# Eight spare edge-row buffers instead of six, with the early gathers of GpSimd issued singly at six points of each step

## The chip, the cores and the metric

One core of one Trainium2 chip runs the whole kernel. The metric is the device time of one execution in microseconds (us), as a median over several executions. The profiler recorded one further execution; its rows are what the argument uses.

## The reference

One layer of a graph network, all in float32: 100,000 nodes with rows of 96 numbers, 25,000 edges sorted by `dst`, 64 attributes per edge.

```
h      = maximum(layernorm(x), 0)                       # 100000 x 96
concat = [h[src], h[dst], edge_attr]                    # 25000 x 256
gated  = sigmoid(concat @ W_e + b_e) * softplus(concat @ W_n + b_n)
out    = x + h + segment_sum(gated, dst) / clip(count(dst), 1)
```

Two accesses depend on indices: the row `x[src]` of each edge must be fetched from anywhere in `x`, and the sum of each node's edges must be added to that node's row of `out`.

## The kernel before, in words

The work is cut into 49 steps. In one step the kernel handles one chunk of 2,048 nodes (16 tiles of 128 rows) and one edge step of 512 edges (four tiles of 128). The stages of different chunks overlap: a DVE step `i` (it runs from -3 to 50) takes the statistics of node chunk `i+3` and of edge step `i`, and finishes the sums of edge step `i-3`. Its order is written out by hand in `step(i)` of each engine. In DVE's step: `newton` (which ends in `shift_done`), three tiles of the node norm (L829, L834, ending in `dve_norm_done`), `equality`, `message`, nine `node_stats` (L738), the one-hot row (L798, `onehot_done`), then a wait for `gathered` of edge step `i`, the node sums (L809) mixed with edge statistics (L858, ending in `stats_done`), and last `rows_to_write` (L752), which writes `final[m % 4]` for `m = i-3` and must first wait until the scatter of step `m-4` has landed.

TensorE picks the `dst` rows, transposes, multiplies by the weights and sums over equal `dst`; ScalarE computes the norms and activations and copies the picked columns (`pick_out`). SyncE issues the loads of node chunks and attributes and the stores of `node_out`.

GpSimd (POOL) issues all indexed transfers, in one fixed order. For each edge step there are four gathers (L413: 128 rows of `x` into one tile of an edge-row buffer) and four scatters (L439: 128 rows of `final` added to `out`). Each is an indirect DMA whose descriptors GpSimd generates itself, so each also takes GpSimd's time. `NS = 4` regular edge-row buffers and `SPARES = 6` spare ones are in use. The spare ones lie at the end of the long tile `dst_t` (the profile calls their writes `dst_t<-in_x,src_idx`), in columns that the picked rows reach only near the end; `spare_until` says up to which step each may be used. `EARLY = NS + SPARES` edge steps are gathered before the first scatter:

```
            look()
            for i in range(EARLY):
                if i >= NS:
                    pool.wait_ge(stats_done, i - NS + 2)
                gather(i)
            i = EARLY
            for j in range(STEPS):
                ...
                if i < gathers_before(j) and edge_reuse[i] <= j + 2:
                    scatter(j, beside=i)
```

`scatter(j, beside=i)` waits for `final_done` of step `j`, then issues four pairs of one gather for step `i` and one scatter for step `j`. `gathers_before(j)` is `min(49, EARLY + ceil(j * (49 - EARLY) / 42))`. `edge_reuse[i]` is the step that last used the buffer of step `i`; `edge_norm_done` of that step must have been reached.

Of the kernel before, what the change touches and what calls it, by code (L numbers as in the profile page):

```python
# [16 lines left out]
TB = 4  # L17
# [6 lines left out]
NS = 4  # L24
# [22 lines left out]
CELLS = 2 * BLOCKS + 1  # L47
LINE = 4 * BLOCKS
LOWS = 3
SPARES = 6  # L50
EARLY = NS + SPARES
SPARE_COL = 23040
LOOK = 4 * P
assert STEPS * TB == TILES and STEPS * CHUNK >= NODES > (STEPS - 1) * CHUNK and LOOK - P > REACH

# [1 line left out]
def build(nc, x, edge_attr, w_e, b_e, w_n, b_n, heads, dst_pad, next_pad, dst_cols, next_cols, src_cols, attr_pairs,  # L57
          out, count_table, low_pad):
    ctx = ExitStack()
    with ctx:  # L60
        def sb(name, shape, dt=FP32):
            return ctx.enter_context(nc.sbuf_tensor(name, shape, dt))
# [4 lines left out]
        def sem(name):  # L67
            return ctx.enter_context(nc.semaphore(name))

        def sems(name, n=NS):  # L70
            return [sem(f"{name}{u}") for u in range(n)]
# [31 lines left out]
        def room(columns, dt=FP32):  # L103
# [18 lines left out]

        assert room_at[0] <= SPARE_COL
        node_x = [sb(f"node_x{u}", [P, R, D]) for u in range(NS)]
        node_out = [sb(f"node_out{u}", [P, R, D]) for u in range(NS)]
        edge_x = [sb(f"edge_x{u}", [P, TB, D]) for u in range(NS)]
        edge_x += [dst_t[:, SPARE_COL + v * TB * D:SPARE_COL + (v + 1) * TB * D].rearrange("p (t d) -> p t d", t=TB)
                   for v in range(SPARES)]
        attr_t = [sb(f"attr_t{u}", [P, TB // 2, P]) for u in range(NS)]
# [77 lines left out]
        low_loaded = sems("low_loaded", LOWS)  # L207
        gathered = sems("gathered", NS + SPARES)
        node_stored = sems("node_stored")
        scattered = sems("scattered", FINALS)  # L210
        stats_done = sem("stats_done")
# [8 lines left out]
        shift_done = sem("shift_done")  # L220
        edge_norm_done = sem("edge_norm_done")
        dve_part_done = sem("dve_part_done")
        dve_norm_done = sem("dve_norm_done")
        node_norm_done = sem("node_norm_done")
        node_sum_done = sem("node_sum_done")
        onehot_done = sem("onehot_done")
        pick_done = sem("pick_done")
        pick_out = sem("pick_out")
# [48 lines left out]
        def spare_until(v):  # L277

            first_half = (SPARE_COL + v * TB * D - BEYOND - REACH) * 2 // GROUP + 1
            return first_half // 2 - 3  # L280

        edge_buffer, edge_reuse, edge_count, user = [], [], [], [-1] * (NS + SPARES)
        for i in range(STEPS):
            free = [b for b in range(NS + SPARES) if b < NS or i <= spare_until(b - NS)]
            b = min(free, key=lambda b: (user[b], b))
# [5 lines left out]
        def edge_rows(i):  # L291
            return edge_x[edge_buffer[i]]
# [19 lines left out]
        def wait(eng, semaphore, value):  # L312
            if value > 0:
                eng.wait_ge(semaphore, value)
# [78 lines left out]
        def _(pool):  # L393
# [11 lines left out]
            def look():  # L405
                pool.wait_ge(first_tile_done, 1)
                pool.sem_inc(pool_go, 1)
                nc.gpsimd.indirect_dma_start(out=look_i, out_offset=None, in_=dst_pad,
                                             in_offset=bass.IndirectOffsetOnAxis(ap=first_tile_i[:, :], axis=0)
                                             ).then_inc(look_loaded, 16)  # L410

            def gather_tile(i, t):
                nc.gpsimd.indirect_dma_start(  # L413
                    out=edge_rows(i)[:, t, :], out_offset=None, in_=x,
                    in_offset=bass.IndirectOffsetOnAxis(ap=src_idx[:, i * TB + t:i * TB + t + 1], axis=0),
                ).then_inc(gathered[edge_buffer[i]], 16)

            def gather(i):
                if i == 0:
                    pool.wait_ge(src_cols_loaded, 16)  # L420
                wait(pool, edge_norm_done, edge_reuse[i] + 1)
                pool.sem_inc(pool_go, 1)
                for t in range(TB):
                    gather_tile(i, t)

            def scatter(j, beside=None):
# [9 lines left out]
                for t in range(TB):  # L436
                    if beside is not None:
# [3 lines left out]
                        out_offset=bass.IndirectOffsetOnAxis(ap=scatter_idx[:, j * TB + t:j * TB + t + 1], axis=0),  # L441
                        bounds_check=NODES - 1, oob_is_err=False, compute_op=ALU.add).then_inc(scattered[j % FINALS], 16)

            look()
            for i in range(EARLY):
                if i >= NS:
                    pool.wait_ge(stats_done, i - NS + 2)
                gather(i)
            i = EARLY
            for j in range(STEPS):  # L450
                while i + 1 < gathers_before(j) and edge_reuse[i + 1] <= j + 2:
# [689 lines left out]
```

## Time and profile before

| what | value |
|---|---|
| median of 3 executions | 689.71 us (689.63 to 690.84) |
| profiled execution, own time | 692.9 us |
| span of its engines' work | 691.1 us |
| busy share PE / weight loads / DVE / ACT / POOL | 76% / 73% / 81% / 73% / 75% |
| mean granted TensorE clock | 0.879 |
| moved by DMA | 119.68 MB, mean 173 GB/s |

A busy share is the time in which the profile shows an instruction running on the engine, divided by the span. Time in which an engine's queue decodes, waits or prepares an issue isn't busy time. The record of an indirect DMA on POOL is the generation of its descriptors, not the transfer.

### The profile page before, as it was taken

To read this page: it belongs to the slowest core of one execution; us is meant where nothing else is said; L and a number is where in the kernel's file an instruction comes from. 1 tells how busy PE (TensorE), PEld (TensorE's weight loads), DVE (VectorE), ACT (ScalarE), POOL (GpSimd) and SP (SyncE) were. 2 spreads that over 40 slices of the span, in tenths; PEclk is the share of its full clock that TensorE was granted. 3 is DMA by queue.
4 is the path that set the end of the run, shared out by engine and by line. 5 is a ranking of instruction groups with operands and counts; after the bars stand their busy time and mean duration, and the time that the engine had idled before them with its cause. 6 is when DMAs were issued, how large, how long until landed. Compare 5 with 4: busy or idle time off the path is not lost.

```text
span 691.1 us, 15181 instructions
## 1 busy us (share of the span) xinstructions
PE 527.5 (76%) x3726; PEld 501.3 (73%) x3726; DVE 563.1 (81%) x2565; ACT 507.0 (73%) x1281; POOL 521.5 (75%) x404
## 2 busy tenths in 40 slices
PE   0057888899979898889997987987898988966700
PEld 0056778788879797788987987976888978866600
DVE  7579989999999999999988889797788888863400
ACT  2066988998989899988977878797877787954200
POOL 5443268888888888888888888888888888888883
PEclk9999999998999999997979798798768797997655
DMA  8556779888888979798977979878768867654331
GB/s 201 121 127 166 217 168 238 190 221 201 211 215 200 233 183 245 177 247 187 227 183 165 214 167 209 187 171 195 192 145 195 212 153 181 125 120 64 38 25 11
DMA packets 259848, 119.68 MB, mean 173 GB/s; under 512 B 236596, under 2 KB 250292, under 8 KB 259764
## 3 DMA queue, kind: packets, MB, share of 16 engines
q1 hardware_dynamic: 211380, 84.44, 47.7%
q0 software_dynamic: 34576, 18.40, 19.6%
q10 hardware_dynamic: 13808, 15.87, 7.7%
q8 instruction: 34, 0.56, 0.3%
q14 instruction: 50, 0.41, 0.2%
HBM read 71.75 MB, written 48.07 MB: 173 GB/s over the span
## 4 chain that ended last, share of the span: by engine, by line
DVE 28%; POOL 28%; issue 15%; ACT 13%; PE 9%; DMA 2%; ACTq 2%; another core or an unknown queue 1%; POOLq 0%; DVEq 0%; SPq 0%
POOL out L439 19%; DVE stats L738 7%; ACT node_out L509 7%; DVE node_out L809 6%; PE pick_ps L1005 6%; POOL edge_x L413 5%; POOL dst_t L413 3%; DVE stats L858 2%; DVE final L752 2%; DVE node_out L829 2%; ACTq L339 1%; DMA dst_t<-in_x,src_idx 1%; ACT src_h L540 1%; DVE onehot L798 1%
## 5 line engine op out<-in xcount | busy, mean ns | idle before, releaser
L439 POOL DMA_INDIRECT out<-final,scatter_idx x196 | 314.1, 1603 | 59.8 <-issue 59.8
L509 ACT ACTIVATE node_out<-node_x,shift,rstd 128x96 f32<-128x96 f32 x637 | 261.2, 456 | 29.3 <-issue 29.1
L1005 PE MATMUL pick_ps<-onehot,node_out 128*96 x1568 | 177.6, 276 | 103.0 <-ACT node_out L509 94.1
L1005 PEld LDWEIGHTS pick_ps<-onehot,node_out 128*96 128x96 f32 x1568 | 171.0, 191 | 115.1 <-issue 114.6
L738 DVE BATCH_NORM_STATS2 stats<-node_x 128x6 f32<-128x96 f32 x784 | 159.8, 247 | 0.1
L809 DVE TENSOR_TENSOR node_out<-node_out,node_x 128x192 f32<-128x192 f32 x392 | 132.8, 341 | 32.5 <-DMA edge_x<-in_x,src_idx 13.9
L413 POOL DMA_INDIRECT dst_t<-in_x,src_idx x100 | 104.8, 1048 | 64.1 <-issue 27.5
L413 POOL DMA_INDIRECT edge_x<-in_x,src_idx x96 | 100.2, 1044 | 30.6 <-issue 29.3
L1060 PE MATMUL z_ps<-w_src,src_t 97*128 97x192 f32 x392 | 106.8, 356 | 5.1 <-issue 4.3
L1061 PE MATMUL z_ps<-w_dst,dst_t 96*128 96x192 f32 x392 | 101.1, 340 | 0.0
L1062 PE MATMUL z_ps<-w_attr,attr_t 128*128 128x192 f32 x392 | 99.2, 335 | 0.0
L1017 PE MATMUL sums_ps<-messages,same 128*128 128x97 f32 x392 | 89.3, 314 | 4.5 <-DVE messages L760 3.7
L1018 PE MATMUL sums_ps<-messages,same_prev 128*128 128x97 f32 x392 | 87.9, 311 | 0.4 <-issue 0.4
L1060 PEld LDWEIGHTS z_ps<-w_src,src_t 97*128 97x128 f32 x392 | 69.7, 204 | 12.7 <-issue 11.2
L515 ACT ACTIVATE log_var<-var 128x20 f32<-128x20 f32 x52 | 11.4, 219 | 87.4 <-DVE var L881 75.3
L1017 PEld LDWEIGHTS sums_ps<-messages,same 128*128 128x128 f32 x392 | 71.5, 227 | 4.2 <-DVE messages L760 3.9
L1061 PEld LDWEIGHTS z_ps<-w_dst,dst_t 96*128 96x128 f32 x392 | 74.3, 202 | 0.0
L1062 PEld LDWEIGHTS z_ps<-w_attr,attr_t 128*128 128x128 f32 x392 | 72.9, 199 | 0.0
L1018 PEld LDWEIGHTS sums_ps<-messages,same_prev 128*128 128x128 f32 x392 | 71.5, 227 | 1.1 <-issue 1.1
L1046 PE MATMUL trans_ps<-ident,src_h 128*96 128x128 f32 x196 | 38.1, 328 | 14.7 <-issue 7.1
L528 ACT ACTIVATE dst_t<-pick_ps 96x336 f32 x98 | 42.9, 437 | 2.7 <-PE pick_ps L1005 2.5
L829 DVE TENSOR_SCALAR node_out<-node_x,rstd,shift 128x96 f32<-128x96 f32 x147 | 40.7, 345 | 1.8
(98 smaller groups left out, 655.4 us busy)
## 6 DMA issues: line engine op xcount, KB each, us to landing
node_x<-in_x SPq DMA_DIRECT2D x48, 768.0 KB
out<-node_out SPq DMA_DIRECT2D x48, 768.0 KB
dst_across<-in_dst_rows ACTq DMA_DIRECT2D x49, 256.0 KB
attr_t<-in_attr_pairs SPq DMA_DIRECT2D x49, 128.0 KB
out<-final,scatter_idx POOLq DMA_INDIRECT x196
low_across<-low_pad ACTq DMA_DIRECT2D x44, 64.0 KB
dst_t<-in_x,src_idx POOLq DMA_INDIRECT x100
edge_x<-in_x,src_idx POOLq DMA_INDIRECT x96
```

Source lines behind the costliest of these rows:

```text
L413: nc.gpsimd.indirect_dma_start(out=edge_rows(i)[:, t, :], out_offset=None, in_=x, in_offset=bass.IndirectOffsetOnAxis(ap=src_idx[:, i * TB ...
L439: nc.gpsimd.indirect_dma_start(out=out, in_=final[j % FINALS][:, t, :], in_offset=None, out_offset=bass.IndirectOffsetOnAxis(ap=scatter_id ...
L509: last = nc.scalar.activation(node_out[n % NS][:, r, :], node_x[n % NS][:, r, :], ACT.Relu, bias=shift[us][:, c:c + 1], scale=rstd[us][:, ...
L738: last = nc.vector.bn_stats(stats[:, TB + r, :], node_x[c % NS][:, r, :])
L809: return nc.vector.tensor_tensor(node_out[d % NS][:, lo:hi, :], node_out[d % NS][:, lo:hi, :], node_x[d % NS][:, lo:hi, :], ALU.add)
L829: last = nc.vector.tensor_scalar(node_out[n % NS][:, r, :], node_x[n % NS][:, r, :], rstd[k % NS][:, s:s + 1], shift[k % NS][:, s:s + 1], ...
L1005: last = nc.tensor.matmul(pick_ps[h][0:D, bass.ds(to[b], WINDOW)], node_out[d % NS][:, h * BLOCKS + b, :], onehot[:, bass.ds(of[b], WINDOW ...
L1017: nc.tensor.matmul(sum_ps[:, t, :], same[:, t, :], cur, start=True, stop=False)
L1018: last = nc.tensor.matmul(sum_ps[:, t, :], same_prev[:, t, :], prev, start=False, stop=True)
L1060: nc.tensor.matmul(z, src_t[0:D + 1, t, :], w_src[0:D + 1, :], start=True, stop=False)
L1061: nc.tensor.matmul(z, dst_t[0:D, e:e + P], w_dst[0:D, :], start=False, stop=False)
L1062: last = nc.tensor.matmul(z, attr_t[k % NS][:, t // 2, :], w_attr[t % 2][:, :], start=False, stop=True)
```

## The change

`SPARES` becomes 8, and the spare buffers begin 768 columns further to the left. `EARLY` is therefore 12. The first 4 edge steps are gathered in one run, as before. The 32 gathers of steps 4 to 11 are issued one by one. Ahead of gather number `q` (0 to 31) GpSimd waits for a point of DVE's step `s - 2`, with `s = q // 6`: the statistics of the step before are done, the shift is done, DVE's part of the node norm is done, the one-hot row is done, and ScalarE has copied the first and the second half of the picked columns. `gathers_before` follows from `EARLY`, and so do the buffers' numbers.

```
-SPARES = 6
+SPARES = 8
 EARLY = NS + SPARES
-SPARE_COL = 23040
+SPARE_COL = 22272
...
+            def early_point(q):
+
+                s, point = divmod(q, 6)
+                if point == 0:
+                    pool.wait_ge(stats_done, s + 1)
+                elif point == 1:
+                    pool.wait_ge(shift_done, s + 1)
+                elif point == 2:
+                    pool.wait_ge(dve_norm_done, s + 1)
+                elif point == 3:
+                    pool.wait_ge(onehot_done, s + 2)
+                else:
+                    wait(pool, pick_out, 2 * (s - 1) + point - 3)
+
             look()
-            for i in range(EARLY):
-                if i >= NS:
-                    pool.wait_ge(stats_done, i - NS + 2)
+            for i in range(NS):
                 gather(i)
+            for i in range(NS, EARLY):
+                for t in range(TB):
+                    early_point((i - NS) * TB + t)
+                    gather_tile(i, t)
```

## Rows read from the trace of the kernel before

**Rows 1.** The page, part 1: busy time, share of the span, instructions.
```profile
span 691.1 us, 15181 instructions
...
PE 527.5 (76%) x3726; PEld 501.3 (73%) x3726; DVE 563.1 (81%) x2565; ACT 507.0 (73%) x1281; POOL 521.5 (75%) x404
```

**Rows 2.** One stretch by windows: length, POOL busy (instructions), clock, DMA share.
```profile
102.30:682.10 579.80, 473.70 (x348) 0.87 0.78 177
```

**Rows 3.** POOL's waits from 102.3 on: total us, times, longest.
```profile
POOL out L439 <- issue: 58.5, 192, 0.3
POOL edge_x L413 <- issue: 24.5, 76, 1.6
```

**Rows 4.** Timeline of POOL, early: start, us, instruction, idle before.
```profile
27.49 0.95 POOL L413 DMA_INDIRECT edge_x<-in_x,src_idx  x1 [0.31 <-issue]
34.74 0.95 POOL L413 DMA_INDIRECT dst_t<-in_x,src_idx  x1 [6.30 <-DVE stats L738]
...
76.28 0.95 POOL L413 DMA_INDIRECT dst_t<-in_x,src_idx  x1 [5.66 <-DVE stats L858]
...
87.85 0.95 POOL L413 DMA_INDIRECT dst_t<-in_x,src_idx  x1 [6.76 <-DVE stats L858]
...
91.62 1.24 POOL L413 DMA_INDIRECT dst_t<-in_x,src_idx  x1 [0.30 <-issue]
93.17 1.69 POOL L439 DMA_INDIRECT out<-final,scatter_idx  x1 [0.30 <-issue]
...
102.30 1.02 POOL L413 DMA_INDIRECT edge_x<-in_x,src_idx  x1 [1.57 <-issue]
```

**Rows 5.** Timeline of POOL, later: where scatters stand alone, and the end.
```profile
273.25 1.94 POOL L439 DMA_INDIRECT out<-final,scatter_idx  x1 [0.30 <-issue]
...
281.07 1.02 POOL L413 DMA_INDIRECT edge_x<-in_x,src_idx  x1 [0.30 <-issue]
...
451.24 1.70 POOL L439 DMA_INDIRECT out<-final,scatter_idx  x1 [0.31 <-issue]
...
458.93 1.12 POOL L413 DMA_INDIRECT dst_t<-in_x,src_idx  x1 [0.30 <-issue]
...
629.56 1.56 POOL L439 DMA_INDIRECT out<-final,scatter_idx  x1 [0.30 <-issue]
...
680.28 1.55 POOL L439 DMA_INDIRECT out<-final,scatter_idx  x1 [0.30 <-issue]
```

**Rows 6.** Timeline of DVE: a shift, one stall, and `final` of steps 0, 1, 21, 48.
```profile
78.82 0.16 DVE L791 SCALAR_TENSOR_TENSOR shift<-mean,rstd 128x20 f32<-128x20 f32 x1
...
87.61 0.55 DVE L752 TENSOR_TENSOR final<-sums_ps,inv_count 128x384 f32<-128x384 f32 x1
...
96.71 0.36 DVE L809 TENSOR_TENSOR node_out<-node_out,node_x 128x192 f32<-128x192 f32 x1 [1.93 <-remote]
...
100.89 0.55 DVE L752 TENSOR_TENSOR final<-sums_ps,inv_count 128x384 f32<-128x384 f32 x1
...
326.09 0.55 DVE L752 TENSOR_TENSOR final<-sums_ps,inv_count 128x384 f32<-128x384 f32 x1
...
655.74 0.56 DVE L752 TENSOR_TENSOR final<-sums_ps,inv_count 128x384 f32<-128x384 f32 x1
```

**Rows 7.** DVE's waits for POOL's transfers, whole span: total us, times, longest.
```profile
DVE node_out L809 <- DMA edge_x<-in_x,src_idx: 13.9, 5, 5.6
...
DVE node_out L809 <- DMA dst_t<-in_x,src_idx: 11.6, 5, 3.1
DVE final L752 <- DMA out<-final,scatter_idx: 11.3, 6, 3.8
...
DVE stats L858 <- DMA edge_x<-in_x,src_idx: 6.3, 1, 6.3
```

**Rows 8.** All gathers by the tile written: ns min/median/max, first and last start.
```profile
L413 POOL DMA_INDIRECT dst_t<-in_x,src_idx x100: 951/1017/1531, 34.7 to 573.7; - x100
L413 POOL DMA_INDIRECT edge_x<-in_x,src_idx x96: 951/1017/1310, 8.6 to 626.4; - x96
```

## The prediction

> **What bounds the kernel now.** I read the page's busy shares first. No engine looks like a bound: DVE has 81%, POOL only 75% [rows 1]. An average over stages hides the answer, so I went to the chain of waits. Its later part consists almost only of POOL's own instructions, one behind the other. Then POOL's timeline, looking for its last gap. The first scatter starts at 93.17 us, and before the gathers at 102.30 POOL idles 1.57 us [rows 4]. After that the idle time ahead of every instruction is 0.30 or 0.31 us, down to the last scatter at 680.28 [rows 5]. The windows view proves it by a sum: from 102.30 to 682.10 POOL has 348 instructions with 473.70 us of busy time in a stretch of 579.80 [rows 2]. The missing 106.10 us are 348 times 0.305 us. That is the constant cost of one more issue, since no wait in this stretch lasts longer [rows 3] (its 1.6 is the gap at 102.30). So "issue" here is no idle time, and POOL is saturated for 84% of the span. Whatever is behind it has slack.
>
> The other engines confirm it from their side. DVE writes `final` of step 1 at 100.89 and of step 21 at 326.09 [rows 6]: (326.09 - 100.89) / 20 = 11.26 us for a step. A POOL step with four gathers and four scatters takes longer, as worked out below. So POOL falls behind until DVE must wait for it, and it does: 13.9 + 11.6 + 11.3 + 6.3 = 43.1 us [rows 7].
>
> **What POOL's steps cost.** The 49 scatter steps of before, by the formula of `gathers_before` with EARLY = 10: steps 0, 14, 28 and 42 to 48 carry no gathers, the other 39 do. Steps 1 to 13 run from 102.30 to 273.25 [rows 4, 5]: 170.95 / 13 = 13.15 us each. Steps 15 to 27 run from 281.07 to 451.24 [rows 5]: 13.09. Steps 29 to 41 run from 458.93 to 629.56 [rows 5]: 13.13. I take 13.12. A step without gathers takes 281.07 - 273.25 = 7.82 and 458.93 - 451.24 = 7.69 [rows 5], mean 7.75. The last seven, from 629.56 to 682.10 at 1.86 for each scatter, take 52.5. The total is 39 x 13.12 + 2 x 7.75 + 52.5 = 579.7, which meets the 579.80 of [rows 2].
>
> **Part 1, two more steps gathered early.** With EARLY = 12 the same formula leaves steps 0, 9, 17, 26, 34 and 42 to 48 without gathers, and 37 steps with them. From scatter step 1 on: 37 x 13.12 + 4 x 7.75 + 52.5 = 568.9. That is 10.7 us less. The same from the other side: eight gathers with at least 0.95 us each [rows 8] and 0.305 of issue are 10.0 us, and with 1.10 each 11.2. So this term lies between 10.0 and 11.2, and I take 10.7.
>
> None of it should come back as a wait. By `edge_reuse`, each gather of the new schedule goes into a buffer whose last user is at least one step behind the scatter beside it. That user's norm on ScalarE is long past, as DVE and ScalarE work several steps ahead of POOL's scatters. The lead of the gathers over the scatters is 11 steps at first and shrinks to 7, the same 7 as before, so DVE isn't starved either.
>
> **Part 2, eight more gathers in the early stretch.** They need POOL time before the first scatter, and there is some. POOL idles 6.30 us ahead of 34.74 and again 6.76 ahead of 87.85 [rows 4], and ahead of each of the four bursts between as much as the 5.66 ahead of 76.28 (5.45 at the least). So the eight gathers cost nothing as long as this idle time covers them. If it didn't, they would cost their 10.7 us again and the change would be worth nothing.
>
> **Part 3, the points.** The last two early gathers wait for `stats_done` at 6 and `shift_done` at 6. The first released the burst that began at 76.28 [rows 4]. The second is the shift, written by 78.98 [rows 6]. POOL starts 0.86 us after an event (`final` of step 1 written at 101.44, gather at 102.30 [rows 4, 6]) and needs 1.25 for the gather, so its early work ends at about 81. Before, it ended with the burst from 87.85 to 92.86 [rows 4], and the first scatter at 93.17 had been held up by it, as `final` of step 0 was written by 88.16 [rows 6]. After, the first scatter can start at about 89.0. This 4.2 us is not gained: four scatters later, at about 96.6, POOL must wait for `final` of step 1, which is written at 101.44 [rows 6], and starts its second scatter step 0.86 later, at 102.30 as before. What counts is whether that moment moves. The 32 single waits are hidden in the same idle time. They issue no DMA besides the gathers, and nothing on SP's or ACT's queue moves. Queued behind each wait on POOL are only the next gathers, the first of which (edge step 4) DVE needs near 96.7 us [rows 6], while by its point it is issued near 29 us.
>
> Both bounds of that moment. Late: a step of DVE now has up to six gathers beside it where it had four. The five steps with bursts last (87.85 - 34.74) / 5 = 10.6 us [rows 4]; the steps with eight POOL instructions beside them last 11.26 [rows 6]. Nearest by rows is something between, so at most 5 early steps x about 1 us = 5 us; since the later steps also carry edge work that the early ones lack, most of this isn't POOL's doing, and I take 0. Early: DVE stalls 1.93 us ahead of 96.71 [rows 6] for a reason the trace doesn't name; it begins at 94.78, 1.6 us after POOL's first scatter. If the earlier scatters take that stall away, 2 us more are won.
>
> Here a rule of the Trainium skill speaks against the change. SBUF — State Buffer, section "Who interferes with whom", says that VectorE in a two-port mode and GpSimd exclude each other for a whole instruction, and elsewhere on the page that a GpSimd DMA then took 3.1 us in place of 0.62. Points right behind the shift put a gather beside exactly such VectorE instructions (`tensor_scalar` at L829 and L834). By that ratio a gather of 0.95 would take 4.75, and the sum is the third rival below. The trace has such neighbours now, all along the saturated stretch, and shows gathers of 0.95 to 1.53 us, median 1.02 [rows 8].
>
> **The sum.** 10.7 + 0 + 0 = 10.7 us. The profiled execution would have 692.9 - 10.7 = 682.2 us (span 680.4). Its own time lies 3.2 above the median of the plain executions, 689.7. I take the same saving there: 679.0 us.
>
> **The rivals.** What a measurement of this kernel can tell from no change is 0.2%, 1.4 us.
>
> First, the early steps stretch, by up to 5 us, and the second scatter step starts that much later: 689.7 - 10.7 + 5 = 684 us at worst. Against it: DVE and ScalarE steps next to a saturated POOL are hardly longer. Chance 8%. Its mirror is the vanished stall, 677 us, chance 7%.
>
> Second, another engine becomes the bound and keeps most of the gain. For it: DVE's busy share is the highest, 81% [rows 1]. Against it: at 11.26 us a step, `final` of step 48 could be written at 100.89 + 47 x 11.26 = 630.1. It was written at 655.74 [rows 6], and POOL needs it only at its last scatter step, some 7.5 us before 682.1, which becomes 664 us after the change. The 34 us between are three times what is taken out. It would decide from a DVE step of 12.0 us ((664 - 100.89) / 47). The time would lie between 686 and 690. Chance 3%.
>
> Third, the other side: the gathers at the points are stretched by what runs on DVE, and POOL comes late to its first scatter. From 28.8 us (1.3 after the gather of 27.49 [rows 4]) 32 gathers have to be made. The second scatter step moves as soon as the first starts after 94.4, and the change is a loss when it starts after 105.1, so from (105 - 28.8) / 32 = 2.4 us per gather on. By the page's ratio, 5.05 us with the issue, it would start near 190, 96 us too late: 689.7 + 85 = 775 us. The rows say 1.25 to 1.83 with the issue [rows 8], the highest still under the threshold. Chance 2%.
>
> Fourth, the change doesn't take effect: POOL's saturated steps lengthen by what was taken out, since the same transfers crowd the DMA queues otherwise. The three stretches of 13 steps differ by only 0.06 us a step while DVE goes from running ahead to waiting, so POOL's pace doesn't depend on its surroundings. 689.7 us, chance 2%.
>
> **How the numbers follow.** The forecast, 679.0, has 78%; its own range is 677.5 to 680.5, from the 10.0 to 11.2 of the gathers and a microsecond for the start. The whole range reaches to the vanished stall with 11.2 and one more microsecond of scatter, 676.0, and to most of the stretched early steps, 683.0. Faster by over 0.2% are the forecast, the first rival with its mirror and most of the second: 95%. Same 3%, slower 2%.
>
> **What the profile after would show.** 48 gathers ahead of the first scatter; that one near 89 us; a gap of about 5 us ahead of the second step, which starts near 102.3; from there 340 POOL instructions with 0.30 us between them and nothing longer; steps 9, 17, 26 and 34 as four scatters in a row; the last scatter ending near 671; DVE's waits for POOL down from 43 to some 32 us. The prediction is wrong if the second step starts elsewhere than 100 to 105 us, if a gap over 0.3 us appears in POOL's row after it, or if early gathers last over 2 us.

## The result and the profile after

The changed kernel took 684.42 us (median of 10 executions, 683.34 to 687.43), the kernel before 690.08 us beside it (10 executions). The ratio is 0.9921, 95% interval 0.9901 to 0.9942: faster by 5.5 us, about half of what was forecast, and outside the range. A second series gave 687.36 us (10 executions), ratio 0.9952, interval 0.9935 to 0.9970. So two series of one kernel lie 2.9 us apart, and smaller differences between kernels of different series are not told apart here.

First, the windows view of POOL's saturated stretch in the kernel after, from its second scatter step to its last scatter (length, busy time, instructions, clock, DMA share, GB/s). It answers [rows 2].

```profile
104.28:674.62 570.34, 466.93 (x340) 0.89 0.79 179
```

There are 340 instructions instead of 348, and 466.93 + 340 x 0.304 is again the whole length. The stretch is 570.34 us long. That of before ended with its last scatter at 680.28 + 1.55 = 681.83 [rows 5] and was 579.5 long: 9.2 less now, where 10.7 was forecast. But it starts at 104.28, not at 102.30 [rows 4]. The timeline of POOL (start, us, instruction, idle time before) shows what lies ahead:

```profile
27.10 0.95 POOL L413 DMA_INDIRECT edge_x<-in_x,src_idx  x1 [0.30 <-issue]
28.36 0.95 POOL L413 DMA_INDIRECT dst_t<-in_x,src_idx  x1 [0.30 <-issue]
...
34.65 0.96 POOL L413 DMA_INDIRECT dst_t<-in_x,src_idx  x1 [0.30 <-issue]
39.78 0.95 POOL L413 DMA_INDIRECT dst_t<-in_x,src_idx  x1 [4.18 <-remote]
...
83.80 0.95 POOL L413 DMA_INDIRECT dst_t<-in_x,src_idx  x1 [0.31 <-issue]
93.39 1.62 POOL L439 DMA_INDIRECT out<-final,scatter_idx  x1 [8.64 <-DVE final L768]
...
104.28 1.02 POOL L413 DMA_INDIRECT edge_x<-in_x,src_idx  x1 [3.28 <-issue]
...
673.07 1.55 POOL L439 DMA_INDIRECT out<-final,scatter_idx  x1 [0.30 <-issue]
```

Early POOL has time to spare: it idles 8.64 us ahead of its first scatter and 3.28 ahead of the second step. It isn't late. It waits for DVE's `final`, and that is late. In the kernel before the first burst ended at 28.44 and POOL was idle until 34.74 [rows 4]. Now the six gathers from 28.36 to 35.61 follow the 16 of the burst without a gap. DVE's timeline beside them:

```profile
25.78 0.63 DVE L754 BATCH_NORM_STATS2 stats<-node_x 128x6 f32<-128x96 f32 x2
26.86 0.26 DVE L754 BATCH_NORM_STATS2 stats<-node_x 128x6 f32<-128x96 f32 x1 [0.45 <-issue]
...
31.80 0.26 DVE L754 BATCH_NORM_STATS2 stats<-node_x 128x6 f32<-128x96 f32 x1 [1.71 <-issue]
33.22 0.26 DVE L754 BATCH_NORM_STATS2 stats<-node_x 128x6 f32<-128x96 f32 x1 [1.15 <-issue]
...
37.41 0.26 DVE L754 BATCH_NORM_STATS2 stats<-node_x 128x6 f32<-128x96 f32 x1 [0.44 <-issue]
39.55 0.19 DVE L883 TENSOR_TENSOR half_diff<-stats 128x20 f32<-128x20 f32 x1 [1.88 <-remote]
```

In the kernel before the same 13 statistics are one row of its timeline:

```profile
31.77 2.16 DVE L738 BATCH_NORM_STATS2 stats<-node_x 128x6 f32<-128x96 f32 x13
```

2.2 us have become 13.8 (25.78 to 39.55). No instruction is longer to speak of: one takes 0.26, and 0.24 to 0.25 in the kernel before. It is the issue between them that takes 0.45, 1.14 or 1.71 us more. ScalarE's logarithm of the variances of step -2 follows this chain, and from here on I use its start as the mark of the early stretch: before, then after.

```profile
34.82 0.22 ACT L515 ACTIVATE log_var<-var 128x20 f32<-128x20 f32 x1 [17.89 <-DVE var L881]
```
```profile
40.47 0.22 ACT L531 ACTIVATE log_var<-var 128x20 f32<-128x20 f32 x1 [23.72 <-DVE var L897]
```

5.65 us are lost there. A part came back: `final` of step 0 is 4.25 us late (91.86 against 87.61 [rows 6]), that of step 1 only 1.98 (102.87 against 100.89), since the unexplained stall ahead of 96.71 [rows 6] is gone. The account of the two profiled executions: 9.2 us less in the saturated stretch, 2.0 later at its start, 0.7 more behind the last scatter (10.0 against 9.3), together 6.5 less of span (691.1 to 684.6).

The kernel before has such stalls too, but I had read past them: DVE waited 2.57, 1.13, 2.54 and 1.80 us between 20.8 and 30.4, beside the second half of its burst of 16 gathers.

### The profile page after: what moved, and what is told of

It is laid out like the page before. It is cut to its first block, busy times and chain, and to the rows that moved or that the text cites. A ratio compares the mean times of both kernels' runs of the same rounds, so it can differ in the third digit from the quotient of the medians.

```text
span 684.6 us, 15173 instructions
## 1 busy us (share of the span) xinstructions
PE 510.6 (75%) x3726; PEld 482.4 (70%) x3726; DVE 563.4 (82%) x2565; ACT 507.0 (74%) x1281; POOL 522.0 (76%) x404
## 4 chain that ended last, share of the span: by engine, by line
POOL 43%; DVE 25%; issue 16%; PE 8%; DMA 4%; ACT 2%; SPq 1%; POOLq 1%; DVEq 0%; another core or an unknown queue 0%; ACTq 0%
POOL out L439 28%; POOL edge_x L413 7%; POOL dst_t L413 7%; DVE stats L754 6%; DVE node_out L825 5%; PE pick_ps L1021 5%; DMA dst_t<-in_x,src_idx 2%; DVE stats L874 2%; DVE node_out L845 2%; DVE final L768 2%; ACT node_out L525 1%; DVE onehot L814 1%; DMA node_x<-in_x 1%; DVE dst_t L683 1%; DMA out<-final,scatter_idx 1%
## 5 line engine op out<-in xcount | busy, mean ns | idle before, releaser
L1021 PE MATMUL pick_ps<-onehot,node_out 128*96 x1568 | 174.7, 273 | 112.8 <-ACT node_out L525 111.6
L1021 PEld LDWEIGHTS pick_ps<-onehot,node_out 128*96 128x96 f32 x1568 | 167.8, 188 | 124.7 <-issue 124.4
L413 POOL DMA_INDIRECT dst_t<-in_x,src_idx x116 | 121.1, 1044 | 51.7 <-issue 30.0
L413 POOL DMA_INDIRECT edge_x<-in_x,src_idx x80 | 83.5, 1043 | 27.4 <-issue 27.1
L1077 PE MATMUL z_ps<-w_dst,dst_t 96*128 96x192 f32 x392 | 98.4, 332 | 0.0
L1033 PE MATMUL sums_ps<-messages,same 128*128 128x97 f32 x392 | 84.7, 301 | 3.8 <-DVE messages L776 3.8
L1034 PE MATMUL sums_ps<-messages,same_prev 128*128 128x97 f32 x392 | 83.3, 298 | 0.0
L1033 PEld LDWEIGHTS sums_ps<-messages,same 128*128 128x128 f32 x392 | 66.9, 214 | 4.0 <-DVE messages L776 4.0
L1034 PEld LDWEIGHTS sums_ps<-messages,same_prev 128*128 128x128 f32 x392 | 67.0, 214 | 0.0
L556 ACT ACTIVATE src_h<-dst_t,shift,rstd 128x96 f32<-128x96 f32 x116 | 44.3, 452 | 0.0
```

The source lines that it names most:

```text
L413: nc.gpsimd.indirect_dma_start(out=edge_rows(i)[:, t, :], out_offset=None, in_=x, in_offset=bass.IndirectOffsetOnAxis(ap=src_idx[:, i * TB ...
L556: last = nc.scalar.activation(src_h[k % 2][:, t, :], edge_rows(k)[:, t, :], ACT.Relu, bias=shift[u][:, t:t + 1], scale=rstd[u][:, t:t + 1])
L1021: last = nc.tensor.matmul(pick_ps[h][0:D, bass.ds(to[b], WINDOW)], node_out[d % NS][:, h * BLOCKS + b, :], onehot[:, bass.ds(of[b], WINDOW ...
L1033: nc.tensor.matmul(sum_ps[:, t, :], same[:, t, :], cur, start=True, stop=False)
L1034: last = nc.tensor.matmul(sum_ps[:, t, :], same_prev[:, t, :], prev, start=False, stop=True)
L1077: nc.tensor.matmul(z, dst_t[0:D, e:e + P], w_dst[0:D, :], start=False, stop=False)
```

## The experiments

All are compared in one table. "Log" is the start of ScalarE's logarithm of step -2, "final 0" that of DVE's `final` of step 0, both from the one profile of the kernel. Ratios are against the kernel before run beside it.

| kernel | spares | early gathers | log | final 0 | median us (runs) | ratio, 95% |
|---|---|---|---|---|---|---|
| before | 6 | 16, pause, bursts of 4 | 34.82 | 87.61 | 690.08 (10) | 1 |
| b_again | 6 | the same | 33.74 | 85.36 | 687.75 (1) | |
| after | 8 | 22, then 6 a step | 40.47 | 91.86 | 684.42 (10) | 0.9901 to 0.9942 |
| a_again | 8 | the same | 41.04 | 92.77 | 687.36 (10) | 0.9935 to 0.9970 |
| c_pause | 8 | 16, pause, 12 in step -1 | 33.08 | 94.44 | 686.33 (11) | 0.9925 to 0.9972 |
| d_before_burst | 6 | 22, then bursts of 4 | 40.66 | 93.02 | 698.24 (4) | 1.0096 to 1.0151 |
| six_8first | 6 | 8, pause, 7 a step | 27.18 | 82.55 | 686.32 (7) | 0.9933 to 0.9965 |
| eight_8first | 8 | 8, pause, 8 a step | 26.93 | 91.64 | 684.72 (6) | 0.9902 to 0.9947 |
| eight_12first | 8 | 12, pause, 8 a step | 26.90 | 90.20 | 684.98 (6) | 0.9921 to 0.9983 |
| small_burst | 6 | 16 + 6 of 128 rows x 32 bytes | 40.94 | 93.61 | 699.01 (1) | |
| slim_burst | 6 | 16 + 6 of 16 rows x 32 bytes | 38.06 | 94.64 | 699.47 (1) | |
| memsets | 6 | 16, then 12 memsets | 32.49 | 84.55 | 687.66 (1) | |
| beside_first | 8 | as after | 36.98 | 91.81 | 681.49 (6) | 0.9861 to 0.9922 |
| eight_spread | 8 | 12, pause, 7 a step | 26.70 | 83.49 | 676.51 (6) | 0.9775 to 0.9838 |
| seven_spread | 7 | 8, pause, 7 a step | 26.20 | 80.12 | 680.49 (6) | 0.9844 to 0.9907 |
| paced_burst | 6 | 16 with memsets between | 27.40 | 83.21 | 687.57 (12) | 0.9966 to 1.0001 |
| paced_eight | 8 | all 48 with memsets between | 27.49 | 79.74 | 679.38 (6) | 0.9840 to 0.9890 |

**Is it the change, or the one execution?** Both kernels again, unchanged.

> The changed kernel once more, for a second profile. In its first profile DVE spent 13.9 us (25.8 to 39.7) on the 13 node statistics of step -2 and the sum behind them, where before needed 2.4 us; ScalarE's second log of the variances starts at 40.47 in place of 34.82. Theory A (the gathers that now follow the first burst without a pause slow DVE's issue): the same stretch again, log at 39 to 42 us, time near 684.5. Theory B (a stall of that execution alone, not due to the change): log back near 35, the first scatter near 88, and a time that varies by 5 us between executions.

> The kernel before once more, for a second profile. Theory A: the log of step -2 again near 34.8, since POOL's first burst ends at 28.4. DVE's four stalls between 20.8 and 30.4 (8.0 us together) come again, as they lie beside the burst. Theory B: the log moves by several us either way, as the stalls are a matter of the single execution.

The log came at 41.04 for the changed kernel and at 33.74 for that before. DVE's stalls beside the six gathers came again. Between these pairs the single execution moves the mark by about 1 us, not by 6. The table has a wider case: beside_first runs the same code as the changed kernel up to its first scatter, and its log is at 36.98. Even so all profiles with a first run of 22 transfers or more (36.98 to 41.04) lie behind all with 16 at full pace (32.49 to 34.82). A difference of 3 us between two marks says nothing. It moves the rest more: b_again's second scatter step began at 98.70 in place of 102.30, with its saturated stretch 577.8 us long. So 2.0 us for the later start was the lucky end: against both profiles of before it is 2.0 to 6.5.

**Take the six gathers away from the first burst.**

```
                 s, point = divmod(q, 6)
+                s = max(s, 1)
```

> The changed kernel, but the six gathers of the first group (they run from 28.4 to 35.6 there) wait for the points of the next step, so that POOL pauses from 28 to 35 us as it did before; all else is the same, and POOL has caught up before its first scatter. Theory A: DVE's statistics are quick again, the log of step -2 at 34.8 to 35.5, the second scatter step at 98 to 100 instead of 104.3, and 679 us, 5 us faster than the changed kernel. Theory B: no difference to the changed kernel beyond 1 us, 684 us.

The log was early, as theory A says: 33.08. The time was not. The six gathers had been moved behind those of the next step, and there POOL now issued a run from 38 to 56 us with hardly a gap. DVE's timeline shows the new stalls, ScalarE's the same ones:

```profile
52.71 0.36 DVE L826 TENSOR_TENSOR node_out<-node_out,node_x 128x192 f32<-128x192 f32 x1 [4.71 <-remote]
...
58.49 0.36 DVE L826 TENSOR_TENSOR node_out<-node_out,node_x 128x192 f32<-128x192 f32 x1 [3.97 <-remote]
```
```profile
52.70 0.45 ACT L545 ACTIVATE dst_t<-pick_ps 96x336 f32 x1 [3.09 <-remote]
58.48 0.45 ACT L545 ACTIVATE dst_t<-pick_ps 96x336 f32 x1 [5.33 <-remote]
```

The stall isn't a matter of the start-up: it goes where the run of gathers goes. These rows also show what kind of wait "remote" is. ScalarE and DVE go on at the same moment, twice, because both wait for the same count: `pick_columns` (L545) and `node_sum` (L826) may start only when TensorE has counted up `pick_done` behind its picks, 16 matmuls for each half. TensorE's last 20 of these matmuls:

```profile
46.68 3.41 PE L1022 MATMUL pick_ps<-onehot,node_out 128*96 x20
```

They end at 50.09 (ends of matmuls are modelled, so take this as near), and no further matmul starts before 63.17. The trace's own record of the count has it go up at 52.59 and at 58.37. The matmul that makes the second count is therefore over some 8 us before the count is seen, and ScalarE isn't slow by itself: it waits for a late count. DVE's stalls in the kernel before are in part of the same kind, and there no end is modelled:

```profile
20.68 0.08 DVE L667 DVE_READ_ACCUMULATOR dst_t<-dst_t,bound 128x1 f32 x1
...
23.33 0.23 DVE L670 TENSOR_SCALAR dst_t<-dst_t 128x8 f32<-128x8 f32 x1 [2.57 <-remote]
```

L670 waits for a count that L667 makes. L667 ended at 20.76, the record of the count is at 23.31. The gaps of 0.45 us and more between the 13 statistics are a second kind, as nothing but the last of them counts and none waits for a count.

**Put them into the kernel before.** Its first six early gathers lose their wait; nothing else is changed.

```
             for i in range(EARLY):
-                if i >= NS:
-                    pool.wait_ge(stats_done, i - NS + 2)
-                gather(i)
+                for t in range(TB):
+                    if (i - NS) * TB + t >= 6:
+                        pool.wait_ge(stats_done, i - NS + 2)
...
+                    gather_tile(i, t)
```

> The kernel before with six buffers, but its first six early gathers are issued right behind the first burst, without the wait for the statistics; nothing else changes. Theory A: DVE's issue is slow beside them, the log of step -2 comes near 40 in place of 34.8, POOL's saturated stretch starts some 5 us later, and the time is 692 to 695 us. Theory B: 690 us, as before.

```profile
40.66 0.22 ACT L520 ACTIVATE log_var<-var 128x20 f32<-128x20 f32 x1 [23.64 <-DVE var L886]
```

The time is 698.24 us: slower than before by 1.0 to 1.5%. This is the clearest proof of the cause. Six transfers issued a few microseconds earlier, into time in which POOL was idle, cost 8 us.

**What of the gather is it?** Behind the burst of the kernel before, first six gathers of a twelfth of the bytes, then six with an eighth of the rows as well, then no gather at all but memsets on POOL. The first two add work that nobody uses.

```
+                if i == NS - 1:
+                    for g in range(6):
+                        nc.gpsimd.indirect_dma_start(
+                            out=junk[:, g, :], out_offset=None, in_=x.rearrange("n (a d) -> (n a) d", d=8),
+                            in_offset=bass.IndirectOffsetOnAxis(ap=src_idx[:, g:g + 1], axis=0),
+                        ).then_inc(junk_loaded, 16)
```

> The kernel before, with six more gathers of 32 bytes for each of the 128 rows (to a tile of their own that nothing reads, and from other addresses) right behind its first burst of 16, so that the burst has 22. The run with six full gathers of 384 bytes there had ScalarE's log of step -2 at 40.66. If the bytes on the DMA queues slow the others: log at 34 to 36. If the descriptors or GpSimd's own work do it, whatever the bytes: log at 39 to 41, 697 us.

```
-                            out=junk[:, g, :], ...   ap=src_idx[:, g:g + 1]
+                            out=junk[0:16, g, :], ...   ap=src_idx[0:16, g:g + 1]
```

> The kernel before, with six more gathers of 16 rows of 32 bytes behind its first burst (small_burst had 128 rows in each, and 40.94 for the log of step -2). If the number of rows, that is of descriptors, matters: log at 33 to 35, as without them. If each indirect transfer counts whatever its rows: log at 39 to 41.

```
+                    for g in range(12):
+                        nc.gpsimd.memset(junk[:, :], float(g)).then_inc(junk_done, 1)
+                        pool.wait_ge(junk_done, g + 1)
```

> The kernel before, with 12 memsets of 128x300 on GpSimd (each about 0.5 us, to a tile that nothing reads) behind its first burst of 16 gathers: GpSimd is as busy up to 35 us as with six more gathers, without descriptors and transfers. If GpSimd's access to SBUF slows DVE: log of step -2 near 40, 697 us. If the indirect transfers do: log at 33 to 36 us, 690 us.

ScalarE's log in the three, in this order:

```profile
40.94 0.22 ACT L524 ACTIVATE log_var<-var 128x20 f32<-128x20 f32 x1 [23.92 <-DVE var L890]
```
```profile
38.06 0.22 ACT L524 ACTIVATE log_var<-var 128x20 f32<-128x20 f32 x1 [21.11 <-issue]
```
```profile
32.49 0.22 ACT L521 ACTIVATE log_var<-var 128x20 f32<-128x20 f32 x1 [15.77 <-DVE var L887]
```

The bytes don't matter (40.94 against 40.66 with full rows). The rows hardly do: with 16 rows the log is 3 us earlier, within what single executions differ by, and `final` of step 0 is as late, 94.64. (Four gathers of the next edge step followed these six without a pause, a run of 26.) Each indirect transfer counts as such. GpSimd's own work doesn't look like it: with memsets the mark is where it was, though the 12 took only 4.8 us (27.87 to 32.70) and not the 7.5 of six gathers. The paced kernels below test it over a longer stretch. These three have one execution each.

**How many are too many.** First fewer gathers in the first burst, the others spread over the points of the later steps.

```
-                s, point = divmod(q, 6)
+                s, point = q // 7 + 1, (0, 1, 2, 3, 3, 4, 5)[q % 7]       # six_8first
+                s, point = q // 8 + 1, (0, 1, 2, 2, 3, 3, 4, 5)[q % 8]    # eight_8first, eight_12first
...
-            for i in range(NS):
+            for i in range(2):                                            # eight_12first: 3
                 gather(i)
```

> Six spare buffers and twelve fewer gathers ahead of the saturated stretch than the changed kernel has in its first 40 us: only edge steps 0 and 1 (8 gathers) are fetched in the first burst, the other 32 early gathers go singly, seven to a step from step -1 on. Theory C (an unbroken run of more than about eight gathers slows the issue of the other engines): no stall of DVE between 20.7 and 30.4, ScalarE's log of step -2 at 27 in place of 34.8, the saturated stretch starts some 8 us earlier than in the kernel before, and 682 us, with the buffers of before. Rival D (the other engines are slow in the stretch of 20 to 40 us for a reason of their own, the start-up): log at 33 to 35 us, 690 us.

> The changed kernel with eight spare buffers, but only 8 gathers in the first burst; the other 40 go eight to a step, at the same six points with two at the node norm and two at the one-hot row. Theory C: log of step -2 at 27, and 671 us (690 less 10.7 for the two steps and 8 for the stalls), unless eight to a step already forms unbroken runs of over ten microseconds, when stalls of 2 to 5 us appear at steps 0 to 3 and it comes to 675 to 680. Rival D: 679 to 684 us.

> The same with 12 gathers in the first burst (it then ends near 23.6 us) and the other 36 eight to a step. Theory C: one or two stalls of DVE between 20.7 and 25 us, log of step -2 at 28 to 30, and 672 to 676 us. Rival D: as with 8 in the first burst, 679 to 684 us.

With 8 or 12 in the burst the log comes at 27: the stalls of the kernel before, 7 to 8 us, are gone, which refutes rival D. With 16 it comes at 32.5 to 35, with 22 at 37 to 41. But what is won there is lost again where eight gathers go to a step, and both times were missed (675 to 680 and 672 to 676 were expected). Both kernels with eight stall at each of the steps -1 to 2; the four waits marked "remote" ahead of DVE's node sums are 3.56, 3.36, 3.94 and 3.42 us with 8 first, and 2.23, 2.67, 3.95 and 4.08 with 12. They stretch DVE's steps until the eight gathers spread over 13 to 14 us. With seven to a step there was one such wait of 2.58 us and one of 0.92, with six (the changed kernel from 42 to 92 us) none in its two profiles and one of 1.88 in that of beside_first. So six to a step, one in 1.75 us, cost next to nothing, and eight to a step, one in 1.7 us on average but in clumps of six to eight mostly at 1.25 to 1.45 us, cost 2 to 4 us in each step. A mean rate alone doesn't tell the two apart.

Six_8first had the start of its saturated stretch 7.2 us earlier than the kernel before (95.08), and a profile of 687.0 us against 692.9. Its gain in the medians is 3.5 us, less than the 8 expected. The stretch of b_again started at 98.70, and against this profile it is 3.6 us earlier: half of the 7.2 lay in the one profile of before. In the first runs I still spoke of unbroken runs; rate or run is told apart by the next pair.

**Rate or unbroken run.** In the kernel before, a memset behind each of the 16 gathers of the burst slows it to one gather in 1.6 to 2.1 us. The run is longer, and POOL's pauses in it are 0.27 to 0.84 us. In the second kernel it is the same for all 48 early gathers, on top of beside_first.

```
                 for t in range(TB):
                     gather_tile(i, t)
+                    if i < NS:
+                        nc.gpsimd.memset(junk[:, :], float(i)).then_inc(junk_done, 1)
+                        pool.wait_ge(junk_done, i * TB + t + 1)
```

> The kernel before, with a memset of 128x300 on GpSimd behind each of the 16 gathers of the first burst, which slows it from one gather in 1.26 us to one in about 1.7; the burst then lasts until 36 us. Theory E (the rate of the gathers is what stalls the others): although POOL is as busy as ever and the run is longer, DVE's stalls between 20 and 31 us are gone, the log of step -2 comes at 27 to 28 in place of 34, and the whole is 683 to 685 us. Theory F (any unbroken stretch of gathers, or any gathers in the start-up stretch): stalls remain, 688 to 692.

> The kernel of beside_first (8 spare buffers, gathers beside the first scatter step too), with the memset behind each of the 48 early gathers, so that none follows another in under 1.7 us. Theory E: no stalls of the other engines up to 90 us, `final` of step 0 near 80, the early gathers end near 90 and the first scatter starts there, 3 us earlier than in beside_first: 676 to 679 us. Theory F: 681 to 684.

It is the pace, not the length of the run or POOL's being busy. In paced_burst DVE has no stall until 36 us, and the log comes at 27.40.

```profile
27.40 0.22 ACT L520 ACTIVATE log_var<-var 128x20 f32<-128x20 f32 x1 [10.23 <-DVE var L886]
```

This line alone wouldn't decide, as only 11 gathers had been issued by then and 12 at full pace gave 26.90; that the other five bring no stall does. But then POOL was behind, issued eight gathers at full pace from 36.98 to 47.2, and DVE's next wait shows it at once:

```profile
48.59 0.36 DVE L814 TENSOR_TENSOR node_out<-node_out,node_x 128x192 f32<-128x192 f32 x1 [3.32 <-remote]
```

This took back a part, and the time, 687.57, can't be told from that of before (interval up to 1.0001). The expected 683 to 685 was missed. Paced_eight, with 48 gathers at one in 1.6 to 2.3 us, has no such wait over its whole early stretch and the earliest `final` of step 0 with eight buffers, 79.74. But its early gathers end only at 90.45, and POOL's first scatter follows at 92.91; 679.38 us is just above the 676 to 679 expected and below the 681 to 684 of theory F.

**A version that beats both.** POOL's gaps of 8.64 and 3.28 us showed room. First the first scatter step gets gathers beside it as well; then 12 gathers first and seven to a step; then seven buffers.

```
-            return min(STEPS, EARLY + -(-j * (STEPS - EARLY) // (STEPS - LEAD - 4)))
+            return min(STEPS, EARLY + 1 + -(-j * (STEPS - EARLY - 1) // (STEPS - LEAD - 4)))
...
-            for i in range(NS):                                           # eight_spread
+            for i in range(3):
...
-                s, point = divmod(q, 6)
+                s, point = q // 7 + 1, (0, 1, 2, 3, 3, 4, 5)[q % 7]
```

> The changed kernel, and the first scatter step too has gathers beside it (edge step 12, whose buffer is free by then), so that one more later step has none. POOL's gap of 3.28 us ahead of the second scatter step goes, as the first then takes 13 us in place of 7.6. POOL works without a gap from its first scatter (93.4) to the end: 3.3 us less, about 681 us against 684 to 687 of the changed kernel. Rival: the gathers beside the first scatters delay `final` of step 1 by an unbroken run, and the gain is under 1 us.

> As beside_first, with the early gathers spread more evenly: 12 in the first burst, a pause, then seven to a step from step -1 on. If the other engines stall because POOL's gathers come faster than about one in 1.7 us over a longer stretch, whatever their order, the first scatter comes at 86 to 90 us (93.4 in the changed kernel) and the time is 675 to 679 us. If only the start-up matters, the first scatter is near 93 and the time 681.

> The same with seven spare buffers and 8 gathers in the first burst, then seven to a step. It gathers 44 tiles early in place of 48. By the rate of one in 1.7 us the early gathers end 7 us earlier and the saturated part has 4 gathers (5.3 us) more: 676 to 680 us, level with the one before. If each early gather beyond 40 were free, it would be 5 us slower than that one.

Beside_first came to 681.49 us, where 681 was worked out; its interval (up to 0.9922) overlaps that of the changed kernel's first series (from 0.9901), so the gain itself is not clear of noise. Eight_spread is the best kernel of the study: 676.51 us, ratio 0.9807 with the interval 0.9775 to 0.9838, 13 us faster than the kernel before, and 8 to 11 faster than the changed one in its two series. Seven_spread, 680.49, lies just above what was expected. ScalarE's log and POOL's timeline of eight_spread:

```profile
26.70 0.22 ACT L531 ACTIVATE log_var<-var 128x20 f32<-128x20 f32 x1 [10.22 <-DVE var L897]
```
```profile
86.68 1.62 POOL L439 DMA_INDIRECT out<-final,scatter_idx  x1 [0.30 <-issue]
...
102.72 0.98 POOL L413 DMA_INDIRECT edge_x<-in_x,src_idx  x1 [4.25 <-issue]
...
664.77 1.55 POOL L439 DMA_INDIRECT out<-final,scatter_idx  x1 [0.30 <-issue]
```

Its first scatter comes 6.7 us earlier than in the changed kernel. A gap of 4.25 us is left ahead of the second step.

## Why the prediction was wrong

The mechanism of the gain was right: POOL's queue sets the end, the two steps gathered early leave it, and nothing is given back in the saturated stretch. No wait over 0.31 us appears in POOL's row once its second scatter step has begun, the count is 340, and steps 9, 17, 26 and 34 are without gathers. The size of this term was 9.2 us in the first pair of profiles, 10.7 forecast; the second pair gives 577.8 less 570.0, 7.8. The pace of a POOL step differs by more between executions (0.04 us a step) than I allowed. Behind the last scatter 0.5 to 0.7 us more were needed, for which the sum had no term.

The step that failed is part 2 with part 3: "So the eight gathers cost nothing as long as this idle time covers them", and for the moment of the second scatter step "I take 0". The idle time did cover them, POOL was never late. I had asked only what the gathers cost the engine that issues them, and not what they do to the others. They cost the early stretch 5.7 to 7.3 us up to the log of step -2, and 2.0 to 6.5 at the start of the saturated stretch, which came at 104.28 and 105.18. My own sign of being wrong, a start outside 100 to 105, was too wide to catch it. (By their own terms two bounds of the ranges should have been 675.5 and 680.7, for 676.0 and 680.5; nothing hangs on it.) The first rival, at 8%, named the sum, "the early steps stretch, by up to 5 us", but with another place and reason, so that its 684 us meets the measured 684.42 by luck: I expected six gathers a step to stretch the steps from 34 us on, and these cost next to nothing. The stretch lay ahead of them, where `early_point` lets the first six pass at once because their points lie in the past. I had even worked out that they would start near 28.8, and counted it as an advantage.

Two readings would have shown it. DVE's row between 20.8 and 30.4 has four waits of 8.0 us in sum, for which the profile names no instruction, beside nothing but the second half of a burst of gathers, and none beside bursts of four. And I had written of the stall ahead of 96.71 that it began 1.6 us after the scatters did; it began, at 94.78, amid eight transfers in a row (87.85 to 100.7 [rows 4]).

The prediction weighed a rule of the Trainium skill (SBUF — State Buffer, section "Who interferes with whom"), which with the ratio given elsewhere on that page makes an estimate of 4.75 us for a gather beside DVE's `tensor_scalar`. The 32 early gathers took 0.95 us in the median and 1.07 at most, so no part of it shows in them. DVE's `tensor_scalar` beside them took 0.3 to 0.4 us each, so even a block for a whole instruction would have been of that size, and the ratio was too much to take. Nor do the ports look like the cause of the stalls: DVE's delayed instructions were statistics whose own duration stayed at 0.26 us, ScalarE waited in c_pause for a count of TensorE's, and memsets, which write SBUF too, changed nothing.

What the runs show is that close indirect transfers hold back DVE's issue and make counts arrive late, DVE's own and TensorE's. Why they do stays open. In the changed kernel the DMA queues were nearly empty at that time (66 GB/s from 30 to 35 us), so it isn't bandwidth, and the two queues that load instructions moved no packet from 25 to 40 us, so late code isn't it either. No run here tests a cause further back. The saturated stretch agrees with the paced kernels: it has one indirect transfer in 1.64 us, gathers and scatters in turn, and in the kernel before no wait of DVE or ScalarE in it is put down to "remote".

## What to carry to other kernels

Work moved into an engine's idle time isn't free until one has looked at what it does to the others; look at the rows of every engine in that stretch, and follow up waits whose releaser the profile can't name, above all where they lie beside the same kind of work. Look up in the kernel which count such a wait needs and when the instruction that makes it ended: where that is long before, the count is late and not the work. A wait that is placed at "points" of another engine does nothing where the points have already passed; see when each is reached. Indirect DMAs from GpSimd are best issued evenly: here 12 at full pace and then seven to a step of 11 us was worth 5.0 us (676.51 against 681.49) over 22 at full pace and then six to a step, with the same number of transfers.

## What the runs showed of the hardware

After some ten gathers at one in 1.26 us, DVE's issue slows: gaps of 0.45, 1.14 or 1.71 us between instructions that normally follow each other in 0.17. Counts arrive late as well, by 2.5 us from DVE to itself (L667, kernel before) and by some 5 and 8 us from TensorE to ScalarE and DVE (c_pause, the ends of the matmuls being modelled). 12 in a row hardly did this (log 26.9), 16 cost 6 to 8 us, 22 between 10 and 14. Evenly spaced at one in 1.6 us or more, 48 brought no such wait (paced_eight). The effect depended neither on the bytes (32 or 384 for a row) nor much on the rows (16 or 128), and not on GpSimd being busy. It ended 2 to 4 us after the run of gathers did.
